# Row maxima without SBUF copies, a later accumulator copy, and products into unread banks in TensorE's waits

### What does this kernel compute?

```python
theta = jnp.einsum('kc,bcn->bkn', w_theta, xf)
phi = jnp.einsum('kc,bcn->bkn', w_phi, xf)
g = jnp.einsum('kc,bcn->bkn', w_g, xf)
attn = jax.nn.softmax(jnp.einsum('bkn,bkm->bnm', theta, phi), axis=-1)
y = jnp.einsum('bnm,bkm->bkn', attn, g)
out = jnp.einsum('ck,bkn->bcn', w_last, y).reshape(B, C, H, W)
...
x = _sep_pass(x, up_filter, axis=2, up=UP, pad=(PAD[2], PAD[3]), gain=g)
x = _sep_pass(x, up_filter, axis=3, up=UP, pad=(PAD[0], PAD[1]), gain=g)
x = jnp.where(x >= 0, x, SLOPE * x) * GAIN
...
kv = jnp.einsum('bhnd,bhne->bhde', k, v) / N
o = jnp.einsum('bhnd,bhde->bhne', q, kv)
u = jax.nn.gelu(jnp.einsum('oc,bchw->bohw', o1_w, o + x), approximate=False)
return jax.nn.gelu(jnp.einsum('oc,bchw->bohw', o2_w, u) + x, approximate=False)
```

### What does the change do?

`maxima` reduces the maxima twice, once into PSUM (full precision) and once into SBUF with rounding, and subtracts; the two copies and their two semaphore steps are gone. ScalarE copies the high accumulator of the block before after the PH copy of a block's first tile and not ahead of it. `keep_warm` issues products of constant weights, 128x512 each, into a bank that nobody reads at that time: 6 and 4 in the ramp of an image, 2 in each of 18 steps of `past`, 4 ahead of `down_rows`, and 2 at each of five waits at the end of layer 3, which makes 60 an image. In the ramp the wait on `thL_done` comes ahead of `rows`.

```diff
             def maxima(b, j):
                 v.wait_ge(a_used, b * (NB * MC) + (j + 1) * MC)
-                v.reduce_max(mxn[:, :], mx8[:, j % 2, :, :], AX.X).then_inc(mx_step, 1)
-                v.wait_ge(mx_step, b * (2 * NB) + (2 * j + 1))
-                v.tensor_copy(mxr[:, :], mxn[:, :]).then_inc(mx_step, 1)
-                v.wait_ge(mx_step, b * (2 * NB) + (2 * j + 2))
-                v.tensor_copy(mxHL[:, :, 0], mxr[:, :].bitcast(f32))
-                v.tensor_tensor(mxHL[:, :, 1], mxn[:, :], mxr[:, :].bitcast(f32), ALU.subtract).then_inc(mx_ready, 1)
-                v.wait_ge(mx_ready, b * NB + (j + 1))
+                v.reduce_max(psZ[:, 0:4], mx8[:, j % 2, :, :], AX.X)
+                v.reduce_max(mxHL[:, :, 0].bitcast(f32r), mx8[:, j % 2, :, :], AX.X).then_inc(mx_step, 1)
+                v.wait_ge(mx_step, b * NB + (j + 1))
+                v.tensor_tensor(mxHL[:, :, 1], psZ[:, 0:4], mxHL[:, :, 0], ALU.subtract).then_inc(mx_ready, 1)
...
                     act.activation(psS[T % NS][:, :], psS[T % NS][:, :], ACT.Exp).then_inc(exp_done, 1)
-                    if i == 0 and not is_first(j):
-                        save_high(g - 1, j - 1)
...
                     act.activation(PH[:, T % NPH, :], psS[T % NS][:, :], ACT.Copy).then_inc(ph_done, 1)
+                    if i == 0 and not is_first(j):
+                        save_high(g - 1, j - 1)
...
+            def keep_warm(to, n):
+                for _ in range(n):
+                    pe.matmul(to[:, :], w3H[:, 0, :], w3H[:, 0:4, :], start=True, stop=True)
...
                 for g in range(NRG + 2):
                     if g < NRG:
                         up(g)
+                    keep_warm(bank[2], 2)
                     if g >= 2:
                         down(g - 2)
...
                 if p == 0:
+                    keep_warm(bank[2], 4)
                     pe.wait_ge(z_done, (b + 1) * NGR + START)
...
+                keep_warm(bank[2], 2)
                 pe.wait_ge(kv_step, 4 * b + 1)
...
+                keep_warm(bank[2], 2)
                 pe.wait_ge(kv_step, 4 * b + 3)
...
+                keep_warm(bank[2], 2)
                 pe.wait_ge(kvm_done, b + 1)
...
+                keep_warm(bank[2], 2)
                 pe.wait_ge(mi_done, b + 1)
...
+                keep_warm(bank[2], 2)
                 pe.wait_ge(gt_done, b + 1)
...
                 pe.wait_ge(g_done, (b + 1) * NB)
+                pe.wait_ge(thL_done, (b + 1) * NB)
+                plain(pe)
+                keep_warm(bank[0], 6)
                 rows(b * NB)
...
                 for s in range(2, LEAD):
                     maxpass(b * NB + 1, 1, s)
+                keep_warm(psYL, 4)
                 blocks(pe, b, one)
```

More of the change, by code:

```diff
@@ L125, in build @@
         mx8, at = place("mx8", at, [128, 2, 4, NB])
-        mxn, at = place("mxn", at, [128, 4])
-        mxr, at = place("mxr", at, [128, 4], f32r)
         mxHL, at = place("mxHL", at, [128, 4, 2])
```

### Where does the old version spend its time?

The page is one execution under the profiler, slowest core; times in us unless marked ns, Lnnn a source line. Parts: engine busy times, 40 slices in busy tenths (PEclk is TensorE's granted clock), DMA queues, the critical chain, the costliest instruction groups (busy, mean ns, idle before and its releaser), DMA issues.

```text
span 6475.3 us, 127327 instructions
## 1 busy us (share of the span) xinstructions
PE 5973.0 (92%) x37240; PEld 4654.7 (72%) x37240; DVE 4454.1 (69%) x8574; ACT 3750.1 (58%) x7171; POOL 3029.7 (47%) x3196
## 2 busy tenths in 40 slices
PE   7999989999899998999999999899999999999999
PEld 4668856678566785668866688566886668766688
DVE  7963679636896368964689545896468954599545
ACT  5764467644676446764467643676446764467643
POOL 5770257702576025760267612576026761267512
PEclk9999999999999999999999999999999999999999
DMA  0000000000000000000000000000000000000000
GB/s 27 1 1 1 1 27 1 1 1 1 27 1 1 1 8 20 1 1 1 20 8 1 1 1 15 13 1 1 1 21 7 1 1 1 27 1 1 1 1 13
DMA packets 22912, 42.56 MB, mean 7 GB/s; under 512 B 3965, under 2 KB 5703, under 8 KB 22343
## 3 DMA queue, kind: packets, MB, share of 16 engines
q1 hardware_dynamic: 22343, 35.75, 1.7%
HBM read 18.96 MB, written 16.78 MB: 6 GB/s over the span
## 4 chain that ended last, share of the span: by engine, by line
PE 61%; DVE 22%; issue 11%; ACT 5%; DVEq 1%; DMA 1%; SPq 0%; ACTq 0%; POOL 0%; POOLq 0%
DVE PL L1016 8%; PE bank L526 7%; DVE mx L975 6%; PE bank L419 4%; PE bank L606 4%; PE bank L337 4%; PE bank L635 4%; PE bank L324 4%; PE bank L338 3%; PE bank L367 3%; PE bank L397 3%; DVE mxr L982 2%; PE bank L586 2%; PE bank L596 1%; PE bank L331 1%
## 5 line engine op out<-in xcount | busy, mean ns | idle before, releaser
L1016 DVE TENSOR_TENSOR PL<-bank,PH 128x512 fp32r<-128x512 f32 x2048 | 1388.3, 681 | 200.8 <-ACT PH L778 192.2
L975 DVE TENSOR_REDUCE mx<-bank 128x1 f32<-128x512 f32 x2048 | 1382.1, 680 | 110.5 <-PE bank L324 108.6
L766 ACT ACTIVATE bank<-bank 128x512 f32<-128x512 f32 x2048 | 1205.2, 588 | 209.9 <-PE bank L338 207.4
L778 ACT ACTIVATE PH<-bank 128x512 fp32r<-128x512 f32 x2048 | 1223.1, 597 | 135.0 <-ACT bank L766 10.3
L1315 POOL TENSOR_TENSOR sumA<-sumA,PH 128x512 f32<-128x512 f32 x896 | 1172.5, 1309 | 143.5 <-ACT PH L778 140.4
L1315 POOL TENSOR_TENSOR sumB<-sumB,PH 128x512 f32<-128x512 f32 x768 | 996.1, 1297 | 171.2 <-ACT PH L778 170.8
L337 PE MATMUL bank<-ThH,PhS 128*128 128x512 f32 x2048 | 863.9, 422 | 48.2 <-DVE PL L1016 46.9
L324 PE MATMUL bank<-PhS,ThH 128*128 128x512 f32 x2048 | 851.8, 423 | 60.5 <-DVE PhS L964 31.3
L397 PE MATMUL bank<-PH,gA 128*128 128x512 f32 x2048 | 830.4, 405 | 19.3 <-ACT PH L778 19.3
L367 PE MATMUL bank<-PL,gA 128*65 128x512 f32 x2048 | 832.8, 407 | 1.5 <-DVE PL L1016 1.1
L338 PE MATMUL bank<-ThL,PhA 66*128 66x512 f32 x2048 | 830.8, 406 | 0.0
(11 more groups left out here) (245 smaller groups left out, 11887.8 us busy)
## 6 DMA issues: line engine op xcount, KB each, us to landing
X_sb<-x SPq DMA_DIRECT2D x64, 256.0 KB, 3.8
out<-oo SPq DMA_DIRECT2D x64, 256.0 KB, 2.8
w<-w SPq DMA_DIRECT2D x1, 576.0 KB
w<-w SPq DMA_DIRECT2D x1, 288.0 KB
wkv<-wkv SPq DMA_DIRECT2D x1, 128.0 KB
dnm_sb<-dnm SPq DMA_DIRECT2D x1, 69.0 KB
wlastH_sb<-wlastH SPq DMA_DIRECT2D x1, 65.0 KB
ident_sb<-ident SPq DMA_DIRECT2D x1, 64.0 KB
```

The lines of the kernel that those rows point to most:

```text
L766: act.activation(psS[T % NS][:, :], psS[T % NS][:, :], ACT.Exp).then_inc(exp_done, 1)
L778: act.activation(PH[:, T % NPH, :], psS[T % NS][:, :], ACT.Copy).then_inc(ph_done, 1)
L975: v.reduce_max(mx8[:, j % 2, t, k:k + 1], psA[s % 2][:, :], AX.X).then_inc(a_used, 1)
L1016: v.tensor_tensor(PL[:, T % NPL, :], psS[T % NS][:, :], PH[:, T % NPH, :].bitcast(f32), ALU.subtract).then_inc(pl_done, 1)
```

### How long did it take before?

| | before |
|---|---|
| time, median of 3 runs | 6517.77 us (6483.99 to 6528.78) |
| profiled execution | 6477.12 us, span 6475.3 us |
| mean granted TensorE clock | 0.961 |
| TensorE busy | 5973.0 us (92%) |
| VectorE busy | 4454.1 us (69%) |
| ScalarE busy | 3750.1 us (58%) |
| GpSimd busy | 3029.7 us (47%) |

### Faster or slower?

The kernel now needs 3.9% less time.

The kernel after the change takes 6252.95 us (median of 4 runs, 6243.8 to 6261.03) against 6509.73 us before (median of 4, 6483.99 to 6528.78): the ratio is 0.9608, 95% interval 0.957 to 0.9645. That is 257 us by the medians. It is less than 257 us because the profiled execution before (6477.12 us) is faster than each of the four timed runs and the one after (6261.03 us) is the slowest of its four.

The account below looks back on a forecast made before the run. VectorE and TensorE were taken to alternate as the limit inside a query block, VectorE at row steps. 6518 - 112 - 78 - 28 - 16 = 6284 us, put at 6295 as part of the clock may not return; range 6220 to 6390 us.

Parts of the forecast that it names:

- The shorter chain: Row steps: cast and copy replaced by one reduce near 0.2 us, 2.0 us off the path in 56 steps, 112 us.
- The clock behind the row steps: After row steps: half-clock stretch of some 3.5 us goes in most blocks, 1.4 us back each, 78 us.
- The later accumulator copy: Block edges: copying after PH lets the PL subtraction overlap, removing most of TensorE's 46.9 us PL waits; 28 us.
- The ramp: Start of an image's attention: shorter chain and a clock held up give 2 us an image, 16 us.
- The pad columns (`past`): Pad-column stage: added products cost about what the clock returns, 0.8 us a group against 0.4 plus 0.46; counted zero.
- The end of layer 3: Layer 3's end: gain or loss from the added products there counted as zero.
- The named way to a slower kernel: 480 added products at half clock, 206 us; dips remain, half the cast's 112 us absorbed; near 6600 us; slower chance 0.02.

### Why was the prediction right, and where its terms were off?

The main cause of the measured 3.9% (6509.73 to 6252.95 us) is the cast of four elements a partition from SBUF to SBUF, which VectorE does before TensorE can turn the row maxima into rows. In 56 row steps on the path it did not end before GpSimd's running sum did: it took 2.3 to 2.4 us in 40 of them, and 1.1 to 1.2 us in 16, where the copy behind it was held for another 1.2 us. Beside an idle GpSimd it took 0.17 us, and reading from PSUM 0.16 us. With the new row maxima alone the attention part took 351.1 us an image instead of 374.7 us, 189 us in all (the two profiled kernels are 216 us apart), and TensorE's wait of 133.7 us ahead of the rows fell to the 11.1 us of the ramps. The forecast was 6295 us within 6220 to 6390 us. Term by term:

- **The shorter chain, 112 us forecast: 2.0 us less on VectorE's path at each of 56 row steps.** Right. With the cast kept and TensorE's wait for it filled by 8 products of constants, which held the clock up, the attention got 68 us shorter; with the cast gone it got 189 us shorter. The difference, 121 us, is the chain itself, if the two parts add up. That a second reduce costs about 0.2 us held too: 176 ns.
- **The clock behind the row steps, 78 us forecast from half-clock stretches that go with the idle time.** Right in mechanism and nearly in size: 68 us in that same kernel with the wait filled, where the half-clock stretches of the attention went from 46 to 0. In the kernel after 2 are left.
- **The later accumulator copy, 28 us forecast.** A gain at the block edges came as forecast, but the term was mis-sized and its wait misread: 56 us in the attention, by the two kernels that differ in it alone (351.1 and 344.1 us an image). The forecast counted only TensorE's wait for the PL subtraction, 46.9 us, and expected most of it to go. Only 12.5 us of it stood at the block edges; these went, and the rest stands in the last block of each image, so that 36.2 us stayed. What the forecast left out was larger: the wait for PH at each block edge, 19.4 us, fell to 1.3 us, and the wait for the maxima went from 21.6 to 11.9 us.
- **The ramp, the start of an image's attention, 16 us forecast.** Missed. The preparation stage got 1.3 us an image longer with the added products (41.7 to 43.0 us), and they and the earlier wait on `thL_done` gave only 0.6 us back in the attention. The shorter chain was worth little there, since the cast took only 0.17 us in the ramps. The step that failed was that a clock held up would pay for ten products there.
- **The pad columns (`past`), zero forecast.** Missed: 15.3 us became 19.5 us, 34 us in all. The forecast set 0.8 us for a group of 7 products at half clock against 0.4 + 0.46 = 0.86 us at full clock with two added products. Measured are 0.87 and 0.98 us (about 0.49 for the seven and 0.51 for the two), 7 images of 8 still had a half-clock stretch in the stage, where a group takes 1.8 us, and the last two steps got two products each as well. Without these products alone the stage took 15.2 us and the kernel 6215.29 us.
- **The end of layer 3, zero forecast.** Right against the kernel before (68.1 and 68.0 us), for a reason that the forecast didn't have. In both kernels with the new row maxima and no added products the clock fell to half for 20.5 us or more at the start of the keys-and-values stage in 6 or 7 images of 8, where it had in 2 of the profiled execution before, and the stage took 74 us. The 4 products ahead of it undo that: they alone brought it from 73.9 to 67.0 us and the kernel from 6284.47 to 6224.12 us. The MLP stage gave another 1.3 us an image.

The forecast time is close in part by luck, as the misses partly cancel in the profiled spans: 28 us more from the accumulator copy and 10 us from the MLP, against 34 us in the pad columns and 21 us at the ramp (16 us forecast, 10 us lost in the preparation, 5 us regained in the attention). The named way to a slower kernel, added products at half clock on the path, occurred in the pad columns at a small part of its 206 us.

What stays open is why the half-clock stretch of the keys-and-values stage came in more images with the new row maxima. Two things differ there: the attention before it is shorter, and TensorE's wait for Yt just ahead of the stage is 0.92 us in place of 0.56 us, while the wait for Z behind that is 0.51 us in both. The longer wait is not needed for it: with the cast kept and TensorE's wait for it filled, the attention was 8.5 us an image shorter, TensorE waited 0.56 us for Yt as before, and the stretch came in 5 of 8 images. Within a kernel the two waits are the same for each image, and the stretch still comes in some images and not in others; that it depends on where in time a wait falls is an argument and was not tried. The counts also vary from one execution to the next as far as the clock tells: the profiled execution before had a mean clock of 0.961, and 14 other runs of that kernel 0.952 to 0.958.

### What carries over to other kernels?

A tiny VectorE copy or cast on the critical path is read by its duration, not its size: if it takes ten times what it takes elsewhere in the same trace, compare its end with the ends of GpSimd's instructions, and let it read from PSUM, or let the reduce write the rounded value. Products that only hold the clock up pay at a wait that a dense stretch follows (4 of them gave 6.9 us an image), and cost their own time in a stretch where TensorE never waits, even one at half clock (36 of them cost 4.3 us an image in the pad columns). They are put in and judged place by place: the same change won at one place and lost at another, and its sum showed neither.

### What did the runs show of the hardware that was not expected?

- A cast of VectorE from SBUF to SBUF can outlast not only the GpSimd sum that ran when it began, but the next one as well: it began at 1761.82, the first sum ended at 1763.00, and it ended at 1764.24. So it was in 40 of 56 row steps; in the other 16 the cast waited for one sum (about 1.2 us) and the copy behind it for the next (1.18 us). From PSUM the same cast took 0.16 us inside a running sum.
- The pad-column stage ran at half clock with TensorE busy in 4.00 of 4.00 us (35 products of 40 to 138 columns, granted clock 0.50). With two products of 512 columns added to each group the same stage was at 1.00 in the window shown, and took longer.
- Half-clock stretches can appear in a stage whose code a change did not touch: one of 20.5 us at the start of keys and values came in 2 of 8 images before and in 7 of 8 with the row maxima alone, where 49 us of the 189 us were lost again. One profiled execution of each shows this, and its cause is open.
